# The head stage, the expert stage and the output store of a three-layer kernel put into one program, with the gates computed earlier

### Which function is being tuned?

```python
# 16 x 64 tokens; H = 8 heads, E = 8 experts, P = 128 columns, K = 2 of 8 experts chosen
def gate(x, w):                       # once with sel_v_w, once with sel_o_w
    probs = sigmoid(einsum('bsd,ed->bse', x, w).reshape(B, S, H, E))
    vals, idx = top_k(probs, K)
    vals = vals / clip(vals.sum(-1, keepdims=True), 1e-9) * route_scale
    return (one_hot(idx, E) * vals[..., None]).sum(-2)        # dense [B, S, H, E]
n = layernorm(x)
q, k = n @ q_w per head, n @ k_w per head
v   = einsum('bshep,bshe->bhsp', n @ v_w per head and expert, gate_v)
att = softmax(einsum('bhqp,bhkp->bhqk', q, k) / sqrt(P))
ctx = einsum('bhqk,bhkp->bqhp', att, v)
out = x + einsum('bshep,hepd->bsd', ctx[:, :, :, None, :] * gate_o[..., None], o_w)
```

### Which lines change?

The heads program and the expert program become one block of instruction streams: `heads_sp`, `heads_pool`, `heads_act`, `heads_dve` and `heads_pe` hold what the five streams of the heads program held, and are called at the head of the expert program's streams. Where the end of a program ordered the two stages, waits on semaphores stand. The first expert products stand ahead of the turn of head 7. The sums and the normalization of the last heads stand behind the first value combination. Gates are computed in three parts of 4, 5 and 11 operations; part 0 of the first pair of tiles stands in step 8 of the self-attention, parts 1 and 2 directly behind the self-attention, and each waits for the logits of its own two tiles only. In GpSimd's stream the scaling of the last tile's attention weights (`weights_scaled(7)`) stands one step earlier. Each tile of 128 x 256 is stored as soon as its sum is there (8 stores of 128 KB) in place of one store of 1 MB by a program of its own.

The diff without changes of indentation (lines keep the indentation that they had, or have):

```diff
@@ -900,3 +900,3 @@
         for step in range(STEPS):
-            if has(step - 2):
+            if has(step - 2) and step - 2 != NT - 1:
                 weights_scaled(step - 2)
@@ -906,2 +906,4 @@
                 next_low(step - 4)
+            if step == NT:
+                weights_scaled(NT - 1)
             if has(step - 3):
@@ -992,3 +994,3 @@
 
-    def dve_program(v):
+    def dve_program(v, beside):
         def softmax(n):
@@ -1038,2 +1040,3 @@
                 norm_of(v, 2 * n + 2, mv2, ve2[:, n:n + 1], rstd2[:, n:n + 1], newt[:, n:n + 1], n2, 7 * n + 3, n2_log)
+            beside(step)
 
@@ -1136,3 +1139,3 @@
 
-def switch_head(nc, d, s, sb, sem):
+def switch_head(nc, d, out, s, sb, sem):
 
@@ -1219,9 +1222,6 @@
 
-        with nc.Block() as block:
-            @block.sync
-            def _(sp):
+        def heads_sp(sp):
                 att_sp(sp)
 
-            @block.gpsimd
-            def _(pool):
+        def heads_pool(pool):
                 for i in range(2):
@@ -1246,8 +1246,3 @@
 
-            @block.vector
-            def _(v):
-                att_dve(v)
-                v.wait_ge(s["gate_in"], 32)
-                v.wait_ge(l_exp, NT)
-
+        def heads_dve(v):
                 def softmax(h, par):
@@ -1266,3 +1261,5 @@
 
-                    count = [9 * part]
+
+                count = [(0, 4, 9)[part]]
+                v.wait_ge(l_exp, 2 * i + 2)
 
@@ -1283,2 +1280,4 @@
                         step(v.tensor_tensor(eq[:, :, :], pr[:, :, :], bc(top1), ALU.is_equal))
+                    return
+                if part == 1:
                         step(v.tensor_tensor(eq[:, :, :], eq[:, :, :], rank, ALU.mult))
@@ -1316,4 +1315,9 @@
                     v.tensor_tensor(out_gate, out_gate, rows.unsqueeze(2).to_broadcast([P, NT, FE]), ALU.mult).then_inc(gate_ready, 1)
+            def early_gates(step):
+                if step == NT:
+                    v.wait_ge(s["gate_in"], 32)
                 gates(0, 0)
+            att_dve(v, early_gates)
                 gates(0, 1)
+            gates(0, 2)
                 for h in range(FH):
@@ -1321,10 +1325,12 @@
                     if 1 + h // 2 < NT // 2:
-                        gates(1 + h // 2, h % 2)
+                    for part in ((0, 1), (2,))[h % 2]:
+                        gates(1 + h // 2, part)
+                if h < FH - 1:
                     denominators(h, h % 2)
-                    if h >= FH - 3:
-                        for n in range(3 * (h - FH + 3), min(3 * (h - FH + 4), FH)):
+                if FH - 3 <= h < FH - 1:
+                    for n in range(3 * (h - FH + 3), 3 * (h - FH + 4)):
                             normalize(n)
+            return denominators, normalize
 
-            @block.scalar
-            def _(act):
+        def heads_act(act):
                 def weights(h, par):
@@ -1384,4 +1390,3 @@
 
-            @block.tensor
-            def _(pe):
+        def heads_pe(pe):
 
@@ -1437,3 +1442,3 @@
                     head(h, h % 2, True)
-                turn(FH - 1, 1)
+            return turn
 
@@ -1459,3 +1464,3 @@
     acc_step = sem("f_acc_step")
-    summed = sem("f_summed")
+    summed, wrote = sem("f_summed"), sem("wrote")
 
@@ -1480,2 +1485,3 @@
         def _(sp):
+            heads_sp(sp)
 
@@ -1487,2 +1493,7 @@
                 reload(h, h % 2)
+            rows = out.rearrange("(n p) f -> n p f", p=P)
+            for n in range(NT):
+                sp.wait_ge(summed, 2 * n + 2)
+                sp.dma_start(rows[n], x2[:, n, :]).then_inc(wrote, 16)
+            sp.wait_ge(wrote, 16 * NT)
 
@@ -1490,2 +1501,5 @@
         def _(pool):
+            heads_pool(pool)
+            pool.wait_ge(s["l_exp"], NT)
+            pool.wait_ge(g_step, GS * NT // 2)
             pool.memset(acc[:, :, :, :], 0.0).then_inc(acc_step, 1)
@@ -1517,2 +1531,4 @@
         def _(act):
+            heads_act(act)
+
             def head(h, par, more):
@@ -1533,2 +1549,4 @@
                         k = 2 * x
+                        if t == 0 and x == 0:
+                            act.wait_ge(gate_ready, h + 1)
                         act.wait_ge(u_full, 4 * i + k + 1)
@@ -1543,2 +1561,4 @@
         def _(v):
+            sums, normalize = heads_dve(v)
+
             def value(h, t, e):
@@ -1561,2 +1581,4 @@
                 k = 2 * x + 1
+                if t == 0 and x == 0 and e == 0:
+                    v.wait_ge(gate_ready, h + 1)
                 if e == 0:
@@ -1602,2 +1624,5 @@
                 value(0, 0, e)
+            sums(FH - 1, 1)
+            for h in range(FH - 2, FH):
+                normalize(h)
             heads(v, head)
@@ -1610,2 +1635,4 @@
         def _(pe):
+            turn = heads_pe(pe)
+
             def values(h, par, t, x):
@@ -1614,2 +1641,4 @@
                     pe.wait_ge(wlo_v, 4 * h + 4)
+                if i == 0:
+                    pe.wait_ge(qk_out, 4 * FH)
 
@@ -1626,4 +1655,7 @@
                 pe.wait_ge(v_step, 8 * i + 8)
+                pe.wait_ge(t_out, 2 * h + 2)
                 if known(i, 1):
                     pe.wait_ge(c_hi, 2 * i)
+                else:
+                    pe.wait_ge(e_step, 2 * FH)
                 pe.matmul(bankC, vh[:, r, :], pT[:, bass.ds(h, 1), t, :].rearrange("p a q -> p (a q)"),
@@ -1638,2 +1670,4 @@
 
+                    if i == 0 and k == 0:
+                        pe.wait_ge(t_out, 2 * FH)
                     if k == 0 and known(i, 1):
@@ -1657,2 +1691,4 @@
                         values(nh, npar, nt, 0)
+                    if h == 0 and t == 0:
+                        turn(FH - 1, 1)
                     context(h, t)
@@ -1710,10 +1746,3 @@
             with ExitStack() as sf:
-                switch_head(nc, d, s, lambda n, sh, dt: sf.enter_context(nc.sbuf_tensor(n, sh, dt)), sem)
-            wrote = sem("wrote")
-            with nc.Block() as block:
-                @block.sync
-                def _(sp):
-                    sp.dma_start(out.rearrange("(n p) f -> p n f", p=P), s["x2"][:, :, :])\
-                      .then_inc(wrote, 16)
-                    sp.wait_ge(wrote, 16)
+                switch_head(nc, d, out, s, lambda n, sh, dt: sf.enter_context(nc.sbuf_tensor(n, sh, dt)), sem)
 
```

More of the change, by code:

```diff
@@ L1218, in flat @@
             return a.rearrange("p g e -> p (g e)")
-        with nc.Block() as block:
-            @block.sync
-            def _(sp):
-                att_sp(sp)
-            @block.gpsimd
-            def _(pool):
[L1227 to L1245, removed]
-            @block.vector
-            def _(v):
-                att_dve(v)
-                v.wait_ge(s["gate_in"], 32)
-                v.wait_ge(l_exp, NT)
[L1253 to L1265, removed]
-                    count = [9 * part]
[L1269 to L1291, removed]
@@ new lines, in heads_sp, with weights, early_weights @@
+        def heads_sp(sp):
+            att_sp(sp)
+        def heads_pool(pool):
+            for i in range(2):
+                pool.memset(pf[i][:, :, :], 0.0).then_inc(zeroed, 1)
+            def weights(h, par):
+                pool.wait_ge(qkw_hi, h + 1)
+                pool.tensor_tensor(wL[par][:, :, :], qkw[:, :, bass.ds(h, 1), :].rearrange("p k a f -> p (k a) f"),
+                                   wH[par][:, :, :].bitcast(F32), ALU.subtract).then_inc(qkw_lo, 1)
+            def early_weights(step):
+                if step in (4, 5):
+                    weights(step - 4, step - 4)
+            att_pool(pool, early_weights)
+            pool_cut(pool, 0, 0, "v", 0)
+            weights(2, 0)
+            for q in range(1, 4):
+                pool_cut(pool, 0, 0, "v", q)
+            for h in range(3, FH):
+                weights(h, h % 2)
+            for q in range(4):
+                pool_cut(pool, 0, 0, "o", q)
@@ new lines, in heads_dve, with softmax, denominators, gates @@
+        def heads_dve(v):
+            def softmax(h, par):
+                v.wait_ge(s_full, h + 1)
+                sc = psC[:, par, :].rearrange("p (n k) -> p n k", n=NT)
+                v.tensor_reduce(mx[:, :], sc, AX.X, ALU.max).then_inc(e_step, 1)
+                v.wait_ge(e_step, 2 * h + 1)
+                v.tensor_tensor(E[:, :, :], sc, mx[:, :].unsqueeze(2).to_broadcast([P, NT, TQ]), ALU.subtract)\
+                 .then_inc(e_step, 1)
+            def denominators(h, par):
+                v.wait_ge(p_ready, 2 * h + 2)
+                v.tensor_reduce(rden[:, NT * h:NT * h + NT], pf[par][:, :, :], AX.X, ALU.add).then_inc(den_read, 1)
+            def gates(i, part):
+                count = [(0, 4, 9)[part]]
+                v.wait_ge(l_exp, 2 * i + 2)
+                def step(op):
+                    count[0] += 1
+                    op.then_inc(g_step, 1)
+                    v.wait_ge(g_step, GS * i + count[0])
+                rank = s["rank"][:, :].unsqueeze(1).to_broadcast([P, NG, FE])
+                tiles = slice(2 * i, 2 * i + 2)
+                def by_head(a):
```

(153 more changed lines are left out.)

101 lines of the change are left out of this document (removed).

### What does the profiler show before the change?

How to read it: one execution, slowest core, us unless ns; L and a number is a source line. 1 busy time by engine, 2 the same in 40 slices (tenths; PEclk the granted TensorE clock), 3 DMA queues, 4 the chain that set the end, 5 groups by cost and what they waited for, 6 DMA issues and landing times. The chain is left out here.

```text
span 1378.0 us, 35935 instructions
## 1 busy us (share of the span) xinstructions
PE 1302.0 (94%) x14426; PEld 1120.9 (81%) x14426; DVE 972.4 (71%) x2490; ACT 825.8 (60%) x1545; POOL 633.4 (46%) x502
## 2 busy tenths in 40 slices
PE   6989999999999999999999995978899999999996
PEld 5579888988988898898889884767788888888885
DVE  7476766676677657766776734759778888888887
ACT  4347777767767776677777673745634444444442
POOL 3624434333444334244334103632266777777764
PEclk9989999999999999999999997999999999999999
DMA  4322323223233323323332126000011101110000
GB/s 132 117 59 74 77 72 93 65 76 82 75 77 88 76 65 77 83 75 83 80 79 66 43 50 235 2 2 1 6 57 62 62 1 62 62 62 1 1 1 31
DMA packets 70293, 86.47 MB, mean 63 GB/s; under 512 B 18304, under 2 KB 56944, under 8 KB 68848
## 3 DMA queue, kind: packets, MB, share of 16 engines
q1 hardware_dynamic: 70128, 84.18, 21.9%
HBM read 54.78 MB, written 3.15 MB: 42 GB/s over the span
## 5 line engine op out<-in xcount | busy, mean ns | idle before, releaser
L458 ACT ACTIVATE pT<-ps,mcols 128x512 f32<-128x512 f32 (+1 forms) x416 | 309.2, 775 | 96.7 <-PE ps L391 56.6
L514 POOL TENSOR_TENSOR cL<-ctx,cH 128x512 fp32r<-128x512 f32 (+1 forms) x64 | 123.0, 1921 | 439.8 <-ACT cH L417 358.1
L470 DVE TENSOR_TENSOR kHL<-ps,kHL 64x512 fp32r<-64x512 f32 (+2 forms) x256 | 146.7, 573 | 190.9 <-ACT kHL L430 186.4
L477 DVE CUSTOM_DVE_ANT_0 ps<-ps,mneg 128x512 f32<-128x512 f32 (+1 forms) x384 | 232.1, 650 | 33.7 <-PE ps L354 31.3
L390 PE MATMUL ps<-qh,kHL 128*128 128x256 f32 (+1 forms) x832 | 218.9, 286 | 0.1
L391 PE MATMUL ps<-q,k 128*128 128x256 f32 (+1 forms) x832 | 214.5, 281 | 0.0
L354 PE MATMUL ps<-kHL,qh 128*128 128x512 f32 (+2 forms) x512 | 174.7, 374 | 7.5 <-issue 3.7
L1538 ACT ACTIVATE f_part<-late_ps,f_gate 128x256 f32<-128x256 f32 x256 | 107.4, 471 | 111.0 <-PE late_ps L1648 111.0
L1555 DVE SCALAR_TENSOR_TENSOR f_vh<-late_ps,f_gate,f_vh 128x128 f32<-128x128 f32 x448 | 157.3, 351 | 21.5 <-PE late_ps L1620 1.3
L1497 POOL TENSOR_TENSOR f_acc<-f_acc,f_part 128x512 f32<-128x512 f32 x128 | 165.4, 1292 | 13.5 <-ACT f_part L1538 13.4
L390 PEld LDWEIGHTS ps<-qh,kHL 128*128 128x128 f32 (+1 forms) x832 | 153.7, 185 | 8.1 <-ACT pT L458 1.6
(11 more groups left out here) (198 smaller groups left out, 2877.3 us busy)
## 6 DMA issues: line engine op xcount, KB each, us to landing
k<-kHL SPq DMA_DIRECT2D x192, 128.0 KB, 2.4
ctx<-in_ctxT SPq DMA_DIRECT2D x32, 512.0 KB, 4.5
vraw<-in_vw SPq DMA_DIRECT2D x8, 1024.0 KB, 5.2
oraw<-in_ow SPq DMA_DIRECT2D x8, 1024.0 KB, 7.2
ctx<-in_ctxT SPq DMA_DIRECT2D x16, 321.0 KB, 4.0
ctx<-in_ctxT SPq DMA_DIRECT2D x16, 256.0 KB, 4.0
m<-in_mask SPq DMA_DIRECT2D x16, 200.1 KB, 4.0
q_store<-pT SPq DMA_DIRECT2D x2, 1024.0 KB, 5.3
```

The source lines that it names most:

```text
L458: act.activation(pT[0:kw, g % PTR, c], psS[0:kw, u % 3, :], ACT.Exp, bias=s["mcols"][0:kw, 1, t, b:b + 1], scale=s["mcols"][0:kw, 0, t, b: ...
L470: v.tensor_tensor(kHL[par][other, 2 * i + g, k0:k0 + w], bank(n)[rows, 0:w], kHL[par][rows, 2 * i + g, k0:k0 + w].bitcast(F32), ALU.subtra ...
L477: v.tensor_tensor_reduce(bank(n)[:, 0:w], bank(n)[:, 0:w], bias, 1.0, -3e38, ALU.add, ALU.max, mx[:, par, i, c:c + 1]).then_inc(maxed, 1)
```

### What were the times without the change?

| | before |
|---|---|
| median of the timed runs | 1376.92 us |
| profiled execution | 1379.77 us, span 1378.0 us |
| TensorE busy | 1302.0 us, 94% |
| VectorE busy | 972.4 us, 71% |
| ScalarE, GpSimd busy | 825.8 us, 633.4 us |
| last logits exponentiated (end) | 923.79 us |
| heads stage with TensorE busy in every us | 943.3 to 979.8 us |
| VectorE busy in 940 to 980 us | 9.42 + 9.55 + 19.00 of 40 us |
| last VectorE operation ends, span ends | 1373.0 us, 1378.0 us |

### What was predicted before the run?

TensorE, 94% busy, was taken to bound the kernel. First heads 9.4, passage 7.0 and end 2.0 us sum to 18.4, so 1376.92 becomes 1358.5; with half a microsecond off the gain 1359.0 us, range 1355.0 to 1363.5.

### What happened to the run time?

Run time went down by 1.1%.

| | median us | runs | ratio to the kernel before, 95% interval |
|---|---|---|---|
| before | 1377.12 | 4 (1375.5 to 1378.52) | |
| changed | 1361.73 | 4 (1357.98 to 1362.9) | 0.9886 (0.987 to 0.9902) |
| changed, timed again beside 13 runs of before (median 1377.93) | 1360.41 | 4 (1358.49 to 1362.01) | 0.9872 (0.9857 to 0.9887) |

A forecast was written before the change was run, and what follows sets the result against it.

The forecast's parts named there:

- three places: Where TensorE waits or runs at the half clock: first heads 9.4 us, passage to experts 7.0, end 2.0; sum 18.4.
- First heads: Softmax of head 0 follows its scores, gates drawn ahead, scaling earlier; turn of head 1 at 940.3 instead of 949.65: 9.4 us.
- 1.90 had been taken: First heads: GpSimd's scaling of 1.90 us, one place earlier, brings the whole chain forward by as much.
- The half microsecond taken off: Heads: VectorE nearly saturated (38.0 of 40 us), so half a microsecond less gain; 1358.5 becomes 1359.0 us.
- Passage from the heads to the experts: Last turn to first output product: products start at 991.2 at full clock, first output product at 998.7, not 1005.71; 7.0 us.
- End: Store issued at 1373.28, span ends at 1378.0; a last 128 KB store lands in about 2.4 us: 2.0 us less.
- The sum, after the half microsecond: Whole kernel: first heads, passage and end sum to 18.4 us, with half a microsecond then taken off.
- the subtraction: Whole kernel: the 18.4 us taken from the total of 1376.92 gives 1358.5, then 1359.0 us with half a microsecond off.
- The slower outcome that was named: Expert stage: VectorE's lag never recovers, 64 tiles pay some 0.35 us each, 22 us in all, so 1381 us; slower chance 0.04.

### Why was the prediction right, and where it was not?

The prediction was 1359.0 us with a range of 1355.0 to 1363.5, and the changed kernel took 1361.73 us, and 1360.41 when timed again (before: 1377.12 and 1377.93). Its sum went by three places where TensorE waits or runs at the half clock.

The main cause of the gain is that TensorE's two long waits of the last layer are gone, with the stretches at the half clock that followed them. The larger one is the wait of 4.99 us ahead of the turn of head 0 (the turn is the eight transposes of a head's softmax weights). With only the twenty gate operations put back between the last logits and the softmax of head 0, the wait came back at 4.88 us, and in its trace the kernel took 5.7 us more. The second is the wait ahead of the turn of head 7: with only that turn put back ahead of the first expert products, the wait of 2.83 us came back, and the trace is 5.0 us longer. The earlier scaling of one tile's weights was worth 2.2 us, and the smaller last store 2.6 us, each by one trace. Timed in the same session, the merged program with all four put back took 15.8 us more than the changed kernel (1376.19 against 1360.41), which agrees with their sum of 15.5; it was 1.7 us (0.3 to 2.9) below the kernel before. How the 15.8 us divide among the four is less sure: reckoned from timed runs through the kernel before, the gates are worth 2.3 to 4.4 us and the turn 1.7 to 3.8.

Point by point:

- First heads, where the prediction took 9.4 us up to the turn of head 1: the traces show 9.66. The mechanism is right. VectorE's idle time in the self-attention did hold the first four gate operations, the other sixteen ended at 925.76 us, before the scores of head 0 began at 926.79, and the turn of head 0 came without a wait. With only the scaling on GpSimd put back, the last logits came 2.13 us later, where 1.90 had been taken.
- The half microsecond taken off because VectorE is nearly saturated in the heads: the traces show 0.89 us. The direction is right, and the size was not worked out. It depended on something that the prediction does not name: VectorE operations that overlap GpSimd's take longer. From the softmax of head 0 to that of head 5 this added 4.19 us in the changed kernel and 1.84 before, and without it VectorE's 36.8 us would have been less than TensorE's 38.2. At head 5 the softmax started 4.06 us after the scores, and with the gates late 1.81 us. TensorE then waited in two heads where it had waited in one.
- Passage from the heads to the experts, 7.0 us predicted: 7.53. The mechanism is right; TensorE does expert products while head 7's weights are computed, and with the turn of head 7 alone put back, 4.84 us of the 7.53 were lost.
- End, 2.0 us predicted: 2.86. The term is too small twice. Its own two numbers, 4.72 us from the issue of the store to the end and 2.4 us for a store of 128 KB, differ by 2.3 and not by 2.0. And the 2.4 us were those of the transfers of that size in the first stage; the stores of the output land in 1.7 us. With one store of 1 MB put back alone, 2.55 us of the 2.86 were lost.
- The sum, after the half microsecond, was 17.9 us against 18.73 in the two traces. Part of that closeness is luck, since two errors offset each other: the three places brought 20.05 us where 18.4 were taken, and 1.32 us went back elsewhere where 0.5 was taken (0.89 in the heads and 0.43 in the expert stage, the latter within the spread).
- The timed gain was 15.4 us (13.5 to 17.9 by the interval) in one comparison and 17.5 (15.6 to 19.7) in the other, so the prediction's 17.9 lies at the upper end of the first interval and within the second. What fits least is the subtraction: a gain read in one profiled execution of 1379.77 us was taken from the median of others, 1376.92. That execution had the half clock for 9.0 us behind the wait for head 7's weights. With the same wait of 2.8 us in a merged program the clock stayed full in one execution and was halved for some 3 us in another. That the profile of before was a costly execution for this reason is inferred from those stretches. In the thirteen later runs of that kernel, too, the slower ones had the lower mean clock: 1379.11 to 1379.37 us at 0.976 or 0.977, and the fastest, 1375.61 us, at 0.981. Against it stands that beside the kernels with one part put back the kernel before took 1379.29 us, and that 13.1 us gained with the gates late plus their 5.7, or 13.7 with the turn early plus its 5.0, give 18.7 to 18.8 us again. Where between 15.4 and 18.8 us the typical gain lies stays open.
- The slower outcome that was named, VectorE behind for all 64 expert tiles, did not come: from the first output product to the last sum the changed kernel took 367.72 us, before 367.29. Ten microseconds into the expert stage VectorE had idle time again (0.36 us ahead of 1000.68).

### What carries over to other kernels?

Look for work that stands in an engine's order between an arrival and the first operation of a long pipeline, and ask whether its own inputs came earlier: here the gates of two tiles waited for the logits of eight. A wait of the bottleneck engine counts with the slower clock behind it, and that stretch can differ between executions (9.0, 3 and 0 us behind the same wait of 2.8 us here), so a gain read from one trace should be given some microseconds of uncertainty: here 18.7 us by the traces were 15.4 and 17.5 in timed runs. And when a late starter is moved forward, look at the engine that feeds the bottleneck, and at what its operations will now overlap with: VectorE, whose operations took longer beside GpSimd's, gave back 0.9 us here.

### What did the runs show of the hardware that was not expected?

- The clock behind a wait. TensorE waited 2.8 us for the same weights in three kernels, each profiled once. In the kernel before, the clock was halved for the 9.0 us that followed, with a second wait of 0.94 us in them; with the turn of head 7 put back, for some 3 us; with all four parts put back, not at all.
- An operation of VectorE on 128 x 1 elements that takes 0.16 us elsewhere took 1.82 us in the changed kernel. It started at 906.84 us, 0.09 us after GpSimd's scaling (906.75 to 908.65), and ended with it. The Trainium skill, SBUF — State Buffer, "SBUF: two separate sides", says that an operation of VectorE with two SBUF inputs and a GpSimd operation that reads SBUF hold a shared pair of ports in turn, each for its whole duration. By that statement, the trace agrees: 906.84 + 1.82 is 908.66. It cost TensorE nothing here: GpSimd had normalized the tile that hung on it by 910.37 us, and TensorE took that tile up at 912.17 without idle time ahead of it.
- The same shows in the heads of the changed kernel: an operation on 128 x 256 elements that takes 0.42 us elsewhere took 1.52 us when it began at 953.89, 0.06 us after one of GpSimd (953.83 to 955.12). Five such operations took 4.19 us more than elsewhere.
- A store of 128 KB landed in 1.7 us and one of 1 MB in 4.3 us, both SBUF to the output; with one store in place of eight the end of the span moved by 2.55 us.
